# Attention with experts: TensorE's loop written out, scatters spread anew, output projection moved

### Which function is being tuned?

```python
xn = layernorm(x)
q, k, v = split(xn @ Wqkv.T + bqkv)          # 16 heads of width 8
att = softmax(where(causal, rope(q) @ rope(k).T / sqrt(8), -inf))
attn = (att @ v) @ Wproj.T + bproj
probs = softmax(xn @ w_router)               # top 2 of 8 experts, capacity 64
expert_in = gather(xn by dispatch)
ffn = combine(gelu(expert_in @ wi) @ wo)     # dispatch and weights from probs
out = x + attn + ffn
```

### What does the change do?

TensorE's attention is written out for all pairs in place of the loop. The output projection of a half pair, and VectorE's addition of it, come one step later: behind the first scores of the next half, and ahead of the second of its maximum reductions. The scatters go at six tiles a step from step 3 on; before, it was four a step up to step 10 and eight from step 11 to step 14. Step and index n count the pairs here, from -1 to 16.

```diff
--- before.py
+++ after.py
@@ -135,7 +135,7 @@
 def sent_until(n):
 
 
-    return max(0, n - 2) if n < 11 else min(PAIRS, 2 * n - 12)
+    return min(TILES, 6 * (n - 2)) if n > 2 else 0
 
 
 def pair_of(view, n):
@@ -479,7 +479,8 @@
 
                 pe.wait_ge(r_hot, 2)
                 pe.wait_ge(p_exp, 3 * STEPS * 2)
-                pe.wait_ge(res_done, 3)
+                pe.wait_ge(res_done, 2)
+                pe.wait_ge(yt_done, 3)
                 for i in range(2):
                     nc.tensor.matmul(bank(i), before[:], hot16[i], start=True, stop=True)
                     nc.tensor.matmul(bank((2, 7)[i]), ones16[:], hot16[i], start=True, stop=True).then_inc(r_ps, 1)
@@ -565,6 +566,12 @@
                         need(pe, p_exp, 3 * m)
                         scores(u, b_, s, 0)
                         scores(u, b_, s, 1).then_inc(s_ps, 1)
+                    if s == 0 and behind:
+                        pe.wait_ge(yt_done, 2 * n - 1 + b_)
+                        for j in range(2):
+                            ins = nc.tensor.matmul(bank(7)[:, P * j:P * j + P], y_t[:, P * j:P * j + P], w_o[:],
+                                                   start=True, stop=True)
+                        ins.then_inc(out_ps, 1)
                     if ahead:
                         max_task(n + 1, w, hw, b_, 4 * s)
                     if main:
@@ -609,15 +616,9 @@
                         first_products(0, 0, 0)
                     if ahead and s == 0:
                         max_task(n + 1, w, hw, b_, 3)
-                    if (k == 1 and behind) or (k == 3 and main):
-                        done = 2 * n - 1 if k < 2 else 2 * n
-                        pe.wait_ge(yt_done, done + 1)
-                        for j in range(2):
-                            ins = nc.tensor.matmul(bank(7)[:, P * j:P * j + P], y_t[:, P * j:P * j + P], w_o[:],
-                                                   start=True, stop=True)
-                        ins.then_inc(out_ps, 1)
-
-            sweep(pe, attend, -1, 3, 13, 17)
+
+            for n in range(-1, PAIRS + 1):
+                attend(n, n % 2, n // 2)
 
             def unit(i, u, h):
                 v = 1 - u
@@ -926,6 +927,12 @@
                         route(n, 2 * k)
                         route(n, 2 * k + 1)
                     for t in range(4 * s, (4, TASKS)[s]):
+                        if t == 1 and behind:
+                            dve.wait_ge(out_ps, 2 * n - 1 + b_)
+                            dve.wait_ge(xres_done, n)
+                            rows = x_res[w][:, 2 * b_:2 * b_ + 2, :]
+                            nc.vector.tensor_tensor(rows, bank(7)[:, 0:T].rearrange("p (j d) -> p j d", j=2),
+                                                    rows, ALU.add).then_inc(res_done, 1)
                         if ahead:
                             chunk, pairs, view = max_tile(t)
                             dve.wait_ge(mx_ps, TASKS * ready + t + 1)
@@ -951,15 +958,6 @@
                         dve.wait_ge(yr_done, done + 1)
                         nc.vector.tensor_tensor(yv, v4[:, :, :, 0:DH],
                                                 y_r[:, :, :, None].to_broadcast([P, 2 * HP, 2, DH]), ALU.mult).then_inc(yn_done, 1)
-                    if (k == 1 and behind) or (k == 3 and main):
-                        done = 2 * n - 1 if k < 2 else 2 * n
-                        b_ = 1 if k < 2 else 0
-                        dve.wait_ge(out_ps, done + 1)
-                        dve.wait_ge(xres_done, n if k < 2 else n + 1)
-                        v = w if k < 2 else u
-                        rows = x_res[v][:, 2 * b_:2 * b_ + 2, :]
-                        nc.vector.tensor_tensor(rows, bank(7)[:, 0:T].rearrange("p (j d) -> p j d", j=2),
-                                                rows, ALU.add).then_inc(res_done, 1)
 
             sweep(dve, attend, -1, 3, 13, 17)
 
@@ -1081,7 +1079,7 @@
 
             def attend(n, u, h):
                 add_bias(n, u, h)
-                for t in range(TP * sent_until(n - 1), TP * sent_until(n)):
+                for t in range(sent_until(n - 1), sent_until(n)):
                     for c in range(2):
                         nc.gpsimd.indirect_dma_start(
                             slot_dram, bass.IndirectOffsetOnAxis(ap=xd_i[:, t, ROW + c:ROW + c + 1], axis=0),
```

### Where does the old version spend its time?

How to read it: one execution, slowest core, us unless ns; L and a number is a source line. 1 busy time by engine, 2 the same in 40 slices (tenths; PEclk the granted TensorE clock), 3 DMA queues, 4 the chain that set the end, 5 groups by cost and what they waited for, 6 DMA issues and landing times.

```text
span 590.6 us, 25480 instructions
## 1 busy us (share of the span) xinstructions
PE 489.3 (83%) x10598; PEld 366.8 (62%) x10598; DVE 358.8 (61%) x730; ACT 313.7 (53%) x528; POOL 304.0 (51%) x293
## 2 busy tenths in 40 slices
PE   4799999679979899789798798888999884979880
PEld 2345455467758778577677677667877762546560
DVE  7988787788957767466576567756777610111110
ACT  3477777325656666466466556646666672432310
POOL 7688888600000782623515416154777764066776
PEclk9899999758999999799799899989999997899995
DMA  4267778612132132122321403213324123255643
GB/s 125 66 190 214 216 206 231 189 34 48 44 83 65 36 100 80 36 72 62 81 67 50 98 22 95 68 33 104 79 58 104 45 58 102 61 129 89 133 49 31
DMA packets 81942, 53.90 MB, mean 91 GB/s; under 512 B 12301, under 2 KB 78431, under 8 KB 80240
## 3 DMA queue, kind: packets, MB, share of 16 engines
q1 hardware_dynamic: 73136, 48.02, 31.0%
q0 software_dynamic: 8704, 4.32, 5.6%
HBM read 28.80 MB, written 29.95 MB: 99 GB/s over the span
## 4 chain that ended last, share of the span: by engine, by line
issue 38%; POOL 22%; PE 19%; DVE 8%; DMA 6%; ACT 4%; POOLq 1%; SPq 1%; ACTq 0%; DVEq 0%
POOL slot_rows L1086 16%; PE PS L464 4%; PE PS L636 4%; DMA stages<-slot_rows 3%; DVE mx L934 3%; ACT xd L661 3%; PE PS L448 3%; POOL shared L1034 2%; PE PS L518 2%; PE PS L498 2%; PE PS L459 2%; DVE qt L810 2%; POOL out L1102 1%; DMA out<-x_in,meta_i 1%; PE PS L510 1%
## 5 line engine op out<-in xcount | busy, mean ns | idle before, releaser
L934 DVE TENSOR_REDUCE mx<-PS 128x4 f32<-128x1024 f32 (+3 forms) x224 | 201.9, 917 | 103.8 <-PE PS L501 103.6
L1086 POOL DMA_INDIRECT slot_rows<-xd x128 | 124.9, 976 | 40.1 <-issue 40.1
L523 PE MATMUL PS<-qt,kt 128*64 128x64 f16 x2048 | 112.9, 198 | 18.5 <-issue 14.7
L1034 POOL TENSOR_TENSOR shared<-shared,b_all 128x512 f32<-128x512 f32 x16 | 20.4, 1273 | 178.2 <-DMA shared<-x 178.1
L498 PE MATMUL PS<-kt,qt 65*64 65x64 f16 (+2 forms) x1536 | 103.9, 233 | 8.3 <-DVE mx L934 8.3
L501 PE MATMUL PS<-kt,qt 128*64 128x64 f16 x2048 | 110.3, 201 | 0.5 <-issue 0.4
L527 PE MATMUL PS<-qt,kt 65*64 65x192 f16 (+2 forms) x1536 | 104.9, 226 | 4.0 <-issue 4.0
L523 PEld LDWEIGHTS PS<-qt,kt 128*64 128x64 f16 x2048 | 90.1, 113 | 24.7 <-issue 16.7
L713 ACT ACTIVATE shared<-PS 128x1024 f32<-128x1024 f32 x64 | 65.6, 1024 | 71.3 <-PE PS L523 69.5
L724 ACT ACTIVATE shared<-PS 128x1024 f32<-128x1024 f32 x64 | 65.6, 1024 | 60.0 <-PE PS L527 60.0
L498 PEld LDWEIGHTS PS<-kt,qt 65*64 65x64 f16 x1536 | 78.0, 116 | 23.5 <-DVE mx L934 12.5
(11 more groups left out here) (104 smaller groups left out, 632.1 us busy)
## 6 DMA issues: line engine op xcount, KB each, us to landing
qk_parts<-parts SPq DMA_DIRECT2D x32, 256.0 KB, 2.6
kt<-qk_parts SPq DMA_DIRECT2D x32, 192.0 KB
qt<-qk_parts SPq DMA_DIRECT2D x32, 192.0 KB
x_in<-x SPq DMA_DIRECT2D x16, 256.0 KB, 3.3
qk_parts<-parts SPq DMA_DIRECT2D x32, 128.0 KB, 2.5
shared<-x SPq DMA_DIRECT2D x16, 256.0 KB
out<-shared SPq DMA_DIRECT2D x16, 256.0 KB, 4.8
slot_rows<-slot_fill SPq DMA_DIRECT2D x16, 132.0 KB, 3.4
```

Source lines behind the costliest of these rows:

```text
L523: ins = nc.tensor.matmul(dst[KQ * s:KQ * s + KQ, 0:KQ], columns(kt[u][b_], P, s, pr, c, c + 1), columns(qt[u][b_], P, s, pr, c, c + 1), st ...
L934: nc.vector.reduce_max(mx[:, b_, pairs[0]:pairs[-1] + 1, chunk], view[:, :, 0:KQ * (chunk + 1)], AX).then_inc(mx_done, 1)
L1086: nc.gpsimd.indirect_dma_start(slot_dram, bass.IndirectOffsetOnAxis(ap=xd_i[:, t, ROW + c:ROW + c + 1], axis=0), xd[:, t, 0:ROW], None, bo ...
```

### What were the times without the change?

| | |
|---|---|
| median of 3 runs | 600.42 us (594.03 to 601.10) |
| profiled execution, its own time | 592.45 us |
| its span | 590.6 us, mean granted TensorE clock 0.931 |
| TensorE matmul (PE) busy | 489.3 us, 83% |
| TensorE weight load (PEld) busy | 366.8 us, 62% |
| VectorE (DVE) busy | 358.8 us, 61% |
| ScalarE (ACT) busy | 313.7 us, 53% |
| GpSimd (POOL) busy | 304.0 us, 51% |

### What was predicted before the run?

TensorE was taken to set the pace in the attention, so what stops it matters. Savings of 20 + 10 + 7 = 37 us from 600.4 gave some 563; predicted 562 us, 549 to 577 in 8 of 10 cases.

### What happened to the run time?

The edit saved 6.7% of the run time.

The kernel after takes 557.65 us in the median (555.21 to 561.88, 4 runs), the kernel before 600.76 (594.03 to 603.31, 4 runs). The ratio is 0.933, with a 95% interval of 0.924 to 0.941: some 40 us less.

A forecast was written before the change was run, and what follows sets the result against it.

The forecast's parts named there:

- The loop: TensorE's attention loop: writing out its four returns, each with a gap of up to 3.6 us, saves about 20 us.
- Code fetched in a straight line should keep up: TensorE's written-out attention: no gaps as at the loop's returns, since the first and last pairs, already written out, show none.
- The projection: Output projection in attention: a step later the y_t copy (16.5 us of waits) is long done; 10 us counted.
- The end: End of attention: GpSimd's scatters finish in step 13, giving about 6 us, plus 1 to 2 from a steady clock.
- The way to the other side: Straight code for ten pairs fetched too slowly, TensorE stalling a few us in each: about 605 us; slower given 0.02.

### Why was the prediction right, and where a size was off?

The main cause of the gain is that TensorE's loop no longer jumps back to its start (returns). With that loop alone put back, the changed kernel took 584.7 us in place of 557.7: 27 of the 43 us between the medians of before and after. Putting back the scatters alone cost 9.8 us, putting back the projection's place alone 5.1; the three add up to 42.0. Each of these is a difference of medians of four runs that spread by 4 to 7 us, so it is known to a few us.

**The loop, counted at 20 us: right in kind, too small.** The prediction read a half batch (the time from one of ScalarE's copies y_t to the next) of 16.2 us at each of four returns, against 10 to 11 elsewhere, and took 5 us a return: a gap of up to 3.6 and some 1.4 of slower running at a lower clock. In the trace before the four halves took 15.1 to 16.6 us, and they fell from 63.6 to 41.1 us together, by 22.5. The gap was read rightly; the slower running was the term that was too small. With the loop alone put back the four gaps sum to 13.3 us, 3.3 each, and in these four halves TensorE is busy 50.2 us where it is 39.5 with the code written out, 2.7 more each. Of the 24.0, 1.6 came out of other waits, which leaves 22.4. The first of these halves shows the clock, with the loop put back and in the kernel after (columns: us, then busy us of TensorE, its weight loads, VectorE, ScalarE and GpSimd with counts, then granted clock, DMA share and GB/s):

```profile
236.51:252.48 15.97, 12.71 (x298) 10.33 (x298) 7.79 (x13) 6.88 (x12) 11.73 (x13) 0.79 0.19 46
```

```profile
237.38:247.47 10.09, 9.72 (x298) 8.14 (x298) 7.67 (x13) 6.87 (x12) 7.73 (x8) 1.00 0.23 58
```

The profiled run with the loop put back is 24.8 us longer than that of the kernel after (the medians differ by 27.1), so 2.4 us lie in the other halves. The loop has a second, shorter gap in every turn, and the halves around it are longer, while some others are shorter. The prediction put this gap at nothing, though the list of TensorE's waits before, 108 to 500 us, has it, at L527, which are scores as well; five of the six lie in the five turns:

```profile
PE PS L527 <- issue: 4.0, 6, 1.1
```

With a loop of four pairs a turn, hence one return, the kernel took 569.3 us, 11.7 more than written out. The return's half is longer by 6.3 us and the halves around the two second gaps by 2.8 and 3.7. These three sum to 12.8; the two profiled runs lie 9.9 apart, so the halves elsewhere gave back 2.9.

**"Code fetched in a straight line should keep up": right.** After the change the list of TensorE's waits has 1.6 us of "issue" (waits for nothing that the profile shows) ahead of scores where it had 14.7 at L523 and 4.0 at L527. The instruction queue of the profile, in packets, MB and share of 16 engines, read before, after:

```profile
q8 instruction: 89, 1.46, 1.0%
```

```profile
q8 instruction: 83, 1.36, 1.1%
```

Straight code moved six packets less, not more. With four returns put back there were 89 again, with one 85. That fits code fetched anew, or for nothing, at a return; which of the two isn't shown. The Trainium skill, page "Runtime: NRT & Kernel Launch", section "Instruction fetch mechanics", says that prefetch is purely sequential and that a taken branch whose target isn't in the window forces a fetch before execution goes on. The trace agrees with that as far as it goes: 3.2 to 3.8 us without a matmul at each return, and 1.1 us at most in front of the scores in the straight code. The page "Advanced Engine Details and Errata" of the Trainium skill, section "Control Flow Timing", gives a compare-and-branch about 108 ns; the gap measured here is some thirty times that, so by that page the branch itself is a small part of it.

**The projection, counted at 10 us: the step whose reason failed.** The prediction saw 16.5 us of waits for y_t, held that the scores put ahead of the projection would cover the copy, and let some of the 0.5 us per half come back as waits for VectorE's maxima. It left out that those scores wait for ScalarE themselves. With the projection alone put back the kernel took 562.8 us, so the move was worth 5.1. The maxima's waits did not grow (8.3 to 8.6 us). What grew was the wait for the exponentials, from 1.3 to 11.4 us. In one half of the profile after, ScalarE's timeline shows why:

```profile
359.59 1.02 ACT L725 ACTIVATE shared<-PS 128x1024 f32<-128x1024 f32 x1 [1.25 <-PE PS L528]
360.51 0.37 ACT L730 COPY y_t<-PS 128x256 f32<-128x256 f32 x1
```

The copy of y_t runs right behind the last exponentials of one of a pair's four steps, on the same engine, and ends only 0.27 us after them (360.88 against 360.61). The next scores write the banks that those exponentials read and wait for them in the code, so they can't begin before 360.61 wherever the projection stands. Before, the wait for the copy covered this one; without it, TensorE waits for the exponentials. Between 147 and 447 us that was 12.8 us in 25 waits for the copy before, and is 8.9 us in 25 waits for the exponentials after: 0.51 a half became 0.36.

**The end, counted at 7 us: right in mechanism, a little small.** GpSimd's last bias addition stood behind its last scatter, and TensorE waited 5.7 us for the sum behind it. The prediction counted this wait, and 1 to 2 us for a clock that does not fall. The traces give 6.9 us for the last three halves and 1.9 behind them; with the old scatters alone put back the kernel took 567.5 us, 9.8 more; in its trace the last half is 9.3 us longer and the experts' part 0.9. That is somewhat over the 8.8, which fits that faster steps of TensorE make the old schedule late by more: in the four pairs' steps 11 to 14 GpSimd needs some 87 us (64 scatters of 1.28 us and four bias additions) however fast TensorE is, and TensorE's wait for that sum grew from 5.7 us before to 8.2. The experts' first eight matmuls show the clock: with the old scatters they take 5.2 us, at a mean granted clock of 0.70, and in the kernel after 3.7, at 1.00.

**The way to the other side, code fetched too slowly:** it did not come. Of the 22 halves in the middle of the attention, written out, most take 10.1 to 10.8 us, and three 11.3 to 11.6. Not every long half is a return: one, from 168 us on, in which TensorE also makes the products that rank the tokens for the experts, was written out before too. It took 16.1 us before and 17.95 after, without a gap of "issue"; its granted clock was 0.89 before and 0.71 after, and why it fell was not tried.

The sum of 37 us was 6 short of the difference of the medians (43.1). Loop and end were counted 7 and 3 too low, the projection 5 too high, by the runs that put each back. That 562 us came within 5 of the measured 557.7 is in part luck, since these errors have opposite signs.

### What carries over to other kernels?

Where one engine sets the pace and its loop body is long (some 2,400 matmuls and weight loads here, by the trace), look for one long period per turn in a row of equal ones, and for "issue" ahead of the first instruction of the turn. Before moving work away from a wait, read what the instruction behind it needs: if the same engine makes that just ahead, only the difference between the two is to be had. And work of an engine in order, such as scatters that nobody waits for, should end well ahead of the last small step queued behind it.

### What did the runs show of the hardware that was not expected?

- The gap at a return hardly grows with the turn: 3.2 to 3.6 us with two pairs a turn, 3.75 at the one return with four.
- Each turn of TensorE's loop has a second gap, the first turn too, which no return precedes. In the two kernels with a loop put back it lies 22.6 to 23.0 us behind the gap of the return, though a turn of four pairs is twice as long. It takes 0.8 to 1.4 us with two pairs a turn (0.5 to 1.1 in the kernel before), 1.9 and 0.9 with four. Neither its cause nor why the halves around it cost more in the longer turn was tried.
- A gap costs more than itself, since the granted clock falls. In the kernel before, around the first return, and just behind (columns as above):

```profile
237.90:246.00 8.10, 4.54 (x79) 3.58 (x78) 1.89 (x4) 1.81 (x3) 6.42 (x7) 0.61 0.28 58
246.00:254.00 8.00, 7.47 (x228) 6.13 (x220) 5.78 (x9) 4.97 (x8) 2.55 (x3) 0.97 0.03 4
```

The mean of 0.61 lies near the lower level, 1.2 GHz (0.5), behind 3.6 us without a matmul; in the next 8 us it is back near 2.4 GHz. So, in the two kernels with a loop put back, a return lengthened its half by 5.4 to 6.3 us, of which the gap is 3.2 to 3.8.
